# Cutting the last group of 32 tiles into 24 and 8, and storing each group's rows of the result when it is done

**Profile.** How to read it: one execution, slowest core, us unless ns; L and a number is a source line. 1 busy time by engine, 2 the same in 40 slices (tenths; PEclk the granted TensorE clock), 3 DMA queues, 4 the chain that set the end, 5 groups by cost and what they waited for, 6 DMA issues and landing times.

```text
span 4952.9 us, 70766 instructions
## 1 busy us (share of the span) xinstructions
PE 2424.0 (49%) x27920; PEld 1765.3 (36%) x27920; DVE 2321.6 (47%) x5058; ACT 1145.5 (23%) x2606; POOL 2764.2 (56%) x2870
## 2 busy tenths in 40 slices
PE   4666766764885787869687200024334242431000
PEld 3555655223663666752466100012222121220000
DVE  8867665778774344444676100032424232331344
ACT  2232332322442344334344000011101010110000
POOL 0000000004772777777777777777777777776773
PEclk8778887876886899979899555555555555555555
DMA  2033342750003811117111200122222121211113
GB/s 78 6 44 40 51 50 35 128 82 23 26 25 30 28 33 27 33 19 144 30 23 16 58 2 2 40 51 58 59 50 65 44 69 40 63 40 40 43 44 89
DMA packets 351817, 226.11 MB, mean 46 GB/s; under 512 B 215535, under 2 KB 311632, under 8 KB 349072
## 3 DMA queue, kind: packets, MB, share of 16 engines
q1 hardware_dynamic: 254208, 164.52, 16.9%
q0 software_dynamic: 92464, 49.28, 6.8%
q10 hardware_dynamic: 4896, 8.92, 0.7%
HBM read 136.08 MB, written 86.40 MB: 45 GB/s over the span
## 4 chain that ended last, share of the span: by engine, by line
POOL 50%; issue 19%; DVE 16%; PE 11%; DMA 3%; ACT 1%; POOLq 0%; SPq 0%; DVEq 0%
POOL arena L478 21%; POOL arena L461 19%; PE bank L492 10%; POOL arena L488 5%; POOL edge_dst_terms L470 5%; DVE arena L1060 2%; DVE arena L1059 2%; DMA arena<-sort_exchange 1%; DVE arena L1065 1%; DVE arena L1064 1%; DVE arena L1341 1%; DVE arena L1346 0%; DMA sort_exchange<-arena 0%; DVE arena L1194 0%; DVE arena L1070 0%
## 5 line engine op out<-in xcount | busy, mean ns | idle before, releaser
L492 PE MATMUL bank<-arena 64*64 64x64 f32 (+12 forms) x25222 | 2120.1, 292 | 1770.2 <-ACT arena L958 1182.0
L492 PEld LDWEIGHTS bank<-arena 64*64 64x64 f32 (+4 forms) x25222 | 1492.4, 164 | 2379.5 <-ACT arena L958 1255.3
L478 POOL DMA_INDIRECT arena<-node_table,arena x1088 | 1032.1, 949 | 331.6 <-issue 331.6
L461 POOL DMA_INDIRECT arena<-node_table,arena x960 | 940.0, 979 | 292.8 <-issue 292.2
L448 POOL DMA_INDIRECT arena<-sorted_keys,key_block_idx x256 | 257.5, 1006 | 444.1 <-DVE key_block_idx L1199 366.3
L441 POOL IOTA arena<- 128x1024 int32 x1 | 1.0, 988 | 786.5 <-DVE h_res L1144 786.5
L960 ACT ACTIVATE bank<-bank 128x512 f32<-128x512 f32 x32 | 18.6, 582 | 1404.0 <-DVE bank L1402 1404.0
L492 PE MATMUL bank<-ident,arena 128*128 128x128 f32 (+2 forms) x1792 | 240.0, 304 | 157.0 <-ACT arena L943 76.9
L1394 DVE COPY arena<-arena 128x4 f32<-128x4 f32 x32 | 5.6, 176 | 645.9 <-DMA arena<-node_table,arena 645.4
L488 POOL DMA_INDIRECT arena<-sums_sorted,arena x256 | 261.7, 1022 | 79.1 <-issue 77.7
L470 POOL DMA_INDIRECT edge_dst_terms<-arena x256 | 251.5, 983 | 84.5 <-issue 84.5
(11 more groups left out here) (378 smaller groups left out, 2860.4 us busy)
## 6 DMA issues: line engine op xcount, KB each, us to landing
arena<-expert_gates SPq DMA_DIRECT2D x64, 512.0 KB, 8.0
arena<-node_table,arena POOLq DMA_INDIRECT x2048
sums_sorted<-arena SPq DMA_DIRECT2D x32, 768.0 KB, 3.3
expert_out<-arena SPq DMA_DIRECT2D x64, 256.0 KB, 2.4
arena<-expert_out SPq DMA_DIRECT2D x16, 1024.0 KB, 5.7
sort_exchange<-arena SPq DMA_DIRECT2D x14, 1024.0 KB, 3.9
early_rows<-arena POOLq DMA_DIRECT2D x15, 768.0 KB, 3.6
arena<-early_rows SPq DMA_DIRECT2D x15, 768.0 KB
```

What stands on the lines that cost most here:

```text
L461: G.indirect_dma_start(out=early_b[j%2][:,c,:],out_offset=None,in_=tbl, in_offset=bass.IndirectOffsetOnAxis(ap=gidx[:,j*CW+c:j*CW+c+1],axi ...
L478: G.indirect_dma_start(out=rch[:,j%NB,c,:],out_offset=None,in_=tbl, in_offset=bass.IndirectOffsetOnAxis(ap=gidx[:,CA+j*CW+c:CA+j*CW+c+1],a ...
L492: mm=lambda o,a,b,st=True,sp_=True: nc.tensor.matmul(o,a,b,start=st,stop=sp_,skip_group_check=True)
```

**Timings so far.**

| what | value |
|---|---|
| median of 3 runs | 4950.83 us (4945.65 to 4962.68) |
| the profiled execution's own time | 4954.59 us |
| its span, first to last instruction | 4952.9 us |
| busy: PE, DVE, ACT, POOL | 49%, 47%, 23%, 56% of the span |
| first of the 256 end gathers | at 4549.0 us |
| last of them | at 4887.4 us |
| store of the result issued | at 4931.8 us |

**Task.**

```python
ee = jnp.exp(e - e_max[dst])
denom = jax.ops.segment_sum(ee, dst, num_segments=M)
alpha = ee / (denom[dst] + 1e-16)
agg = jax.ops.segment_sum(h[src] * alpha[:, :, None], dst, num_segments=M).reshape(M, 16) + b_gat
scores = _layernorm(agg, ln_gamma, ln_beta).reshape(M, HEADS, NUM_EXPERTS).mean(1)
topk_s, topk_i = jax.lax.top_k(scores.reshape(Bc, Nc, NUM_EXPERTS), 2)
w = jax.nn.softmax(topk_s, axis=-1)
for ei in range(NUM_EXPERTS):
    g = jnp.where(topk_i == ei, w, 0.0).sum(-1)
    out = out + g[..., None] * (gelu(x @ W1[ei] + b1[ei]) @ W2[ei] + b2[ei])
```

**Change tried.** It alters the last stage alone.

- The groups become `GROUPS=((0,32),(32,64),(64,96),(96,120),(120,128))`: three of 32 tiles, one of 24, one of 8. The buffers of a group are the first n tiles of the old ones (`EndBuffers.cut`). The gathers are the same 256 in the same order; they raise five semaphores in place of four.
- The store of `H` is cut into five, one for each group, each issued when VectorE has raised `s_fn` for that group. VectorE raises it with the last addition to `H` of the group; the small copy L1514 is gone.
- The loop of loads on SyncE is written out. Before it waits for a group's `s_fn`, SyncE issues the loads up to and with the first block of the next group.

```diff
+class EndBuffers:
+    def cut(self,n):
+        F=EndBuffers()
+        F.agg=self.agg[:,0:n]; F.asq=self.asq[:,0:n]; F.sc8=self.sc8[:,0:n]; F.m8=self.m8[:,0:n]; F.dd=self.dd[:,0:n]; F.w12=self.w12[:,0:n]
+        F.q4=self.q4[:,:,0:n]; F.wf4=self.wf4[:,0:n]; F.st=self.st[:,:,0:n]; F.nx=self.nx[:,:,0:n]; F.den=self.den[:,0:n]
+        return F
...
-        GT=32; NG=NT//GT
+        GT=32; GROUPS=((0,32),(32,64),(64,96),(96,120),(120,128)); NG=len(GROUPS)
...
-            def y_in(i,first):
-                for b in range(2):
-                    if not first: sp.wait_ge(s_yu,2*i+b-1)
-                    sp.dma_start(yb[b],yv[:,bass.ds((i*2+b)*8,8),:]).then_inc(s_yl[b],16)
-            y_in(0,True)
-            with sp.Fori(1,NT//16) as i:
-                y_in(i,False)
-            sp.wait_ge(s_fn,1)
-            sp.dma_start(out.rearrange("(n p) f -> p n f",p=P), H[:,:,:]).then_inc(s_out,16)
-            sp.wait_ge(s_out,16)
+            def y_in(k):
+                if k>=2: sp.wait_ge(s_yu,k-1)
+                sp.dma_start(yb[k%2],yv[:,k*8:k*8+8,:]).then_inc(s_yl[k%2],16)
+            o3=out.rearrange("(n p) f -> p n f",p=P)
+            y_in(0); k=1
+            for g,(ta,tb) in enumerate(GROUPS):
+                while k<min(tb//8+1,NT//8): y_in(k); k+=1
+                sp.wait_ge(s_fn,g+1)
+                sp.dma_start(o3[:,ta:tb,:],H[:,ta:tb,:]).then_inc(s_out,16)
+            sp.wait_ge(s_out,16*NG)
...
-                F=FS[g%2]; ts=slice(g*GT,(g+1)*GT)
+                ta,tb=GROUPS[g]; GT=tb-ta; F=FS[g%2].cut(GT); ts=slice(ta,tb)
...
-                dve.wait_ge(s_eg[g],32*GT)
+                dve.wait_ge(s_eg[g],32*(tb-ta))
...
-                    k=g*(GT//8)+u; b=k%2
+                    k=ta//8+u; b=k%2
...
-                    lk(V.tensor_tensor(v,v,yt[:,:,0:D],ALU.add))
-            V.tensor_copy(rowbase[:,:],rowp_f[:,:]).then_inc(s_fn,1)
+                    last=V.tensor_tensor(v,v,yt[:,:,0:D],ALU.add)
+                    if u<GT//8-1: lk(last)
+                last.then_inc(s_fn,1)
+                dve.wait_ge(s_fn,g+1)
```

More of the change, by code:

```diff
@@ L144, in prog @@
         s_xa=sem("exp_arguments_ready"); s_xd=sem("exp_done"); s_ct=sem("carry_ready"); s_cp=sem("carry_transposed"); s_ca=sem("carry_exp_arguments"); s_ce=sem("carry_exp_done")
-        s_fg=sem("first_ends_gathered"); s_fw2=sem("first_ends_ready"); s_fs=sem("first_ends_scattered"); s_eg=[sem(f"ends_gathered_{g}") for g in range(NT//32)]
+        s_fg=sem("first_ends_gathered"); s_fw2=sem("first_ends_ready"); s_fs=sem("first_ends_scattered"); s_eg=[sem(f"ends_gathered_{g}") for g in range(5)]
         s_na=sem("node_exp_arguments"); s_ne=sem("node_exp_done")
@@ L269, in prog @@
         for k in range(2):
-            F=Lane(None,None,None,None,0); FS.append(F)
+            F=EndBuffers(); FS.append(F)
             F.agg=fa_([GT,16]); F.asq=fa_([GT,16]); F.sc8=fa_([GT,8]); F.m8=fa_([GT,8]); F.dd=fa_([GT]); F.w12=fa_([GT,2])
@@ L487, in _ @@
                 for h,at in ((0,ends),(1,ends2)):
-                    G.indirect_dma_start(out=at[:,t,:],out_offset=None,in_=sums_d,in_offset=bass.IndirectOffsetOnAxis(ap=eidx[:,h*NT+t:h*NT+t+1],axis=0)).then_inc(s_eg[t//GT],16)
+                    G.indirect_dma_start(out=at[:,t,:],out_offset=None,in_=sums_d,in_offset=bass.IndirectOffsetOnAxis(ap=eidx[:,h*NT+t:h*NT+t+1],axis=0)).then_inc(s_eg[[g for g,(a,b) in enumerate(GROUPS) if a<=t<b][0]],16)
         @block.tensor
@@ L965, in _ @@
             for g in range(NG):
-                F=FS[g%2]
+                F=FS[g%2].cut(GROUPS[g][1]-GROUPS[g][0])
                 log_and_exp()
@@ L1456, in _ @@
                 e4=lambda t: t.unsqueeze(2).broadcast_to((P,GT,4))
-                dve.wait_ge(s_eg[g],32*GT)
+                dve.wait_ge(s_eg[g],32*(tb-ta))
                 V.tensor_tensor(E[:,:,20:24],E[:,:,20:24],e4(none_[:,ts]),ALU.add)
-                lk(V.tensor_tensor(E2[:,:,20:24],E2[:,:,20:24],e4(none_[:,NT+g*GT:NT+(g+1)*GT]),ALU.add))
+                lk(V.tensor_tensor(E2[:,:,20:24],E2[:,:,20:24],e4(none_[:,NT+ta:NT+tb]),ALU.add))
                 lk(V.tensor_tensor(F.den,E[:,:,20:24],esf[:,ts,:],ALU.max))
```

**Outcome.** Faster: a run takes 0.6% less time than it did.

The changed kernel takes 4921.8 us (median of 6 runs, 4915.86 to 4928.53); the runs of the kernel before beside it have a median of 4952.11. The ratio is 0.994, with a 95% interval of 0.9929 to 0.9951: faster by 0.6%, or 30.3 us between the two medians, where 29.0 were forecast. The profiled execution has a span of 4923.8 us where the prediction's sum said 4923.9.

What follows compares the result with a forecast made beforehand. GpSimd held half the chain of waits; the end was gathers, 41.7 us of VectorE, 21.1 of store in a row. Gains of 11.4 (VectorE) and 17.6 (store) took 29.0 off the 4952.9 span; median forecast 4922 us, range 4910 to 4937.

Steps and rivals of the forecast that it cites:

- VectorE's earlier end: Last groups: VectorE begins 20.0 us earlier and does 8.8 us more work; with the small copy gone, 11.4 us gained.
- The smaller last store: End of the kernel: only 256 KB stored last, a tail of 3.5 us in place of 21.13, 17.6 us gained.
- end stage: Time from the issue of the first end gather to the end of the span; the forecast's sum gives 374.9 us.
- The two gate parts: VectorE's gate work in the last two groups: 18.4 us for 24 tiles, 11.9 for 8, against 21.56 for 32.
- The first rival: Gate parts of the last two groups don't shrink with fewer tiles: 12.8 us more, 4935 us; chance 0.04.
- The start of the group of 24: VectorE needs only the first 240 gathers, so it starts 19.98 us earlier, at 4869.9 us.
- the mis-sized term: Last store of 256 KB: lands 3.1 us after its issue, 1.9 us of that not scaling with size.
- The rival of the stores that hold the gathers: Between groups, GpSimd stands still 5.5 us for each 1024 KB store: gain shrinks to 12.5 us, 4938; chance 0.06.
- the slower case: Between groups, each store keeps GpSimd for 14.7 us or more; at 16 us the time is 4970; chance 0.02.
- The rival that the last store inherits its queue: The last store waits for earlier ones in its queue, leaving VectorE's gain alone: 4939 us; chance 0.02.
- The loads: Expert-output loads in the last groups cost nothing, 7.8 us of cover; a rival had VectorE wait 1.8 us, chance 0.04.
- Work beside work: Last 16 gathers beside the group of 24's gate part: 1.6 us slower but hidden; 0.1 us added for VectorE.

Runs made afterwards that it cites:

- e1: The changed kernel's groups of 24 and 8, but the whole result stored once behind the last group: 4940.12 us, ratio 0.9979 to the kernel before.
- e8: The changed kernel run again without any edit: 4918.94 us, ratio 0.9939 to the kernel before.
- e3: The changed kernel with two stores only, 3840 KB behind the group of 24 and 256 KB at the end: 4922.56 us, ratio 0.9942 to before.
- e5: The changed kernel with its last 32 tiles as two groups of 16: 4916.14 us, ratio 0.9937 to the kernel before.
- e2: The changed kernel with four groups of 32 as before, each group stored when done: 4932.78 us, ratio 0.9968 to the kernel before.
- e4: The changed kernel with its last 32 tiles as groups of 16, 8 and 8: 4910.6 us, ratio 0.9922 to the kernel before.
- e11: The changed kernel with each block's multiplication in the first three groups covering one tile of eight, results wrong: 4917.33 us, ratio 0.9922 to before.
- e12: The kernel of e4 (groups of 16, 8 and 8) run again: 4913.43 us, ratio 0.9916 to the kernel before.
- e7: The changed kernel with four groups of 32 and one store; only loads written out and flag on last addition remain: 4951.61 us, ratio 1.0006 to before.
- e10: The changed kernel with its last 32 tiles as four groups of 8: 4914.16 us, ratio 0.9925 to the kernel before.

**Why the prediction was right.**

The mechanism is the predicted one. VectorE's earlier end was put at 11.4 us, and e1 has 11.5. The smaller last store was put at 17.6, and the changed kernel is 17.1 us (17.9 in e8) below e1.

That the times agree as closely as they do, 4921.8 for a sum of 4921.8 and 4923.8 for 4923.9, is luck. The first gather came 0.5 us from where it was in the profile that the sum starts from, while in the other executions it came up to 16.2 us away. The sum started from a median of 4950.83, of three runs; all six runs of before have 4952.11. The fair comparison is the end stage: 4923.9 - 4549.0 = 374.9 was predicted, 375.3 and 374.5 were measured.

By its own steps, predicted and measured in the first execution:

| step | predicted | measured |
|---|---|---|
| group of 24 starts | 4869.9 | 4870.45 |
| its gate part | 18.4 | 18.46 |
| its end | 4903.4 | 4903.97 |
| gate part of the group of 8 | 11.9 | 11.75 |
| last write to `H` | 4920.3 | 4920.76 |
| landing of the last store after its issue | 3.1 | 2.6 |
| from that issue to the end of the span | 3.5 | 3.0 |
| end of the span | 4923.9 | 4923.8 |

- *The two gate parts.* The line through three sizes holds down to small ones. In the group of 8 the elementwise instructions of 128 elements take 0.28 to 0.29 us and those of 32 take 0.18 to 0.19. The first rival, a dearer cut, is out.
- *The start of the group of 24* was 0.5 us late on the profile's clock. Counted from the first gather, the sum's 4869.9 - 4549.0 gives 320.9; the first execution has 322.0, so 1.1 late, and e8 321.1.
- *The store* was the mis-sized term, by 0.5 us: my part that doesn't scale was too big. The last stores of the kernels and the big one of e3, five sizes in all, lie within 0.2 us of 1.4 us plus 4.8 us for each 1024 KB: 2.6 for 256 KB (2.6 measured), 3.8 for 512 (3.8, the last store of e5), 6.2 for 1024 (6.2, the last of e2), 19.4 for 3840 (19.6), 20.6 for 4096 (20.7). The earlier stores took up to 0.4 us more than this line: 5.4 for 768 KB, where it has 5.0, and 4.2 for 512 KB in e4. Late start and short store cancelled.
- *The rival of the stores that hold the gathers* is ruled out by e2 and e3, and with it the slower case, its harsher form. *The rival that the last store inherits its queue* exists as a mechanism, but is small: with 3840 KB in front, which had 2.8 us to go, it cost 1.3 us.
- *The loads* stayed hidden. In none of the executions did VectorE wait ahead of a block, although the slowest load of the changed kernel landed after 10.7 us, more than the 7.8 of cover that the prediction counted.
- *Work beside work*: the last 16 gathers were to lose 1.6 us beside the gate part and lost 0.7 (20.67 us from 4868.03 to 4888.70, for 19.98). That VectorE's work is what holds gathers is shown by e11 for the block part; for the gate part it is read from the timelines alone. The table of "GPSIMD Engine Reference", section "Specifications", in the Trainium skill names the SBUF interfaces as shared with VectorE, with contention where VectorE's instructions have two SBUF inputs. The slow gathers agree with it: the gather of 2.93 us in e4 lies beside a multiplication of two such inputs, and the one of 1.41 us in e11 beside an addition of two.

The formula of "DMA: Bandwidth & Descriptors" in the Trainium skill, section "Anatomy of one DMA — SWDGE (gpsimd) path", which I set aside, is fitted there to DMAs issued by GpSimd; these stores are issued by SyncE. Its estimate for the last store is the measured 2.6 us. For 1024 KB it gives 4.4 where the trace has 6.2 to 6.4, and for 4096 KB 11.6 against 20.7. Against the line above, its fixed part is too big and its rate too fast for these rows of 256 bytes, and near 256 KB the two errors cancel.

Open is what moves the first gather by up to 26 us between executions. Most of it is there already at the one IOTA instruction at the end of the first part's recurrence, whose line in the view by source line reads as follows in e2 and in e1:

```profile
L450 POOL IOTA arena<- x1: 990/990/990, 786.2 to 786.2; 128x1024 int32 x1
```

```profile
L451 POOL IOTA arena<- x1: 988/988/988, 812.0 to 812.0; 128x1024 int32 x1
```

That instruction came between 785.2 and 812.0 us in the twelve executions; e12 has 808.7 there, with the very kernel that made 788.7 in e4. From there to the first gather the times lie within 8.1 us of each other (3751.3 to 3759.4). So most of the difference arises in the first 800 us, in code that no kernel here changes. The windows from 500 to 550 us, first of e1 and then of e2, show what goes with it (the last three numbers of a line are clock, DMA share and GB/s):

```profile
500.00:550.00 50.00, 37.82 (x548) 32.53 (x550) 26.70 (x52) 11.89 (x30) 0.00 (x0) 0.71 0.40 54
```

```profile
500.00:550.00 50.00, 37.55 (x554) 28.77 (x550) 30.46 (x63) 21.11 (x54) 0.00 (x0) 0.86 0.71 76
```

The three executions that were late at the IOTA (e1, e7 and e12, from 808.6 on) had a mean granted TensorE clock, as a share of its upper level, of 0.77 to 0.78 between 400 and 550 us. The other nine (785.2 to 797.3) had 0.84 to 0.88. The late start thus goes with a lower clock in that stretch. No run here varies it, so which of the two causes the other, and what starts it, stays open.

**What to carry to other kernels.**

Where the end of a kernel is a producer, a group of work and a store in a row, ask of each what part of it the last item needs: cut the last group so that the consumer's chain and the producer's last item end together (16, 8 and 8 here). Four groups of 8 brought nothing more, with VectorE the bound. Let the finished parts leave before the last one, each by itself or together (e3), since then little more than the last piece's landing is paid. Judge such a change from a mark just ahead of it, when what lies before varies by as much as the gain.

**What was not expected of the hardware.**

The load issued right behind a 1024 KB store kept SyncE's queue for 4.28 us, where most loads take 0.36 or 0.37 us to issue and the slowest of the kernel before took 1.34:

```profile
4844.44 0.38 SPq L412 DMA_DIRECT2D out_dram<-h_res  x1
4844.86 4.28 SPq L406 DMA_DIRECT2D arena<-expert_out  x1
```

Behind a store of 512 KB it was 1.23 us (e4), behind one of 256 KB 0.58 (e10). Here it cost nothing, because VectorE was idle for 26 us. A load that is needed sooner may have to go ahead of the store; no run tries this.

A single gather can be held for longer than the instruction beside it: 2.93 us in e4 (2.92 in e12) against a multiplication of 2.29 us, reaching into the addition that follows.
